# The routing of each batch done inside the pruned attention of the batch after next, with the fallback's products at the end of the attention

**Profiler page.** How to read it: one execution, slowest core, us unless ns; L and a number is a source line. 1 busy time by engine, 2 the same in 40 slices (tenths; PEclk the granted TensorE clock), 3 DMA queues, 4 the chain that set the end, 5 groups by cost and what they waited for, 6 DMA issues and landing times. The chain is left out here.

```text
span 2166.5 us, 28649 instructions
## 1 busy us (share of the span) xinstructions
PE 1894.5 (87%) x8625; PEld 1127.3 (52%) x8625; DVE 1284.1 (59%) x3049; ACT 976.7 (45%) x2515; POOL 610.0 (28%) x781
## 2 busy tenths in 40 slices
PE   7794857899899999892896999999879999999997
PEld 5452534454454454441664666565545656566653
DVE  2483436888988989982453112122267677766655
ACT  4232549999999999970232211111123232323220
POOL 2010005556555555551444000100143122211100
PEclk9897988999999999996666899999989999999999
DMA  5522752112112112203422233434321121100000
GB/s 195 233 88 90 248 191 62 56 55 67 58 51 68 59 48 68 64 29 117 164 88 76 97 125 118 150 112 136 105 75 59 35 64 44 26 20 25 10 10 20
DMA packets 166815, 184.31 MB, mean 85 GB/s; under 512 B 19620, under 2 KB 145819, under 8 KB 165696
## 3 DMA queue, kind: packets, MB, share of 16 engines
q1 hardware_dynamic: 159424, 158.57, 22.4%
q0 software_dynamic: 6144, 16.18, 2.4%
q10 hardware_dynamic: 1152, 8.39, 0.9%
HBM read 118.68 MB, written 58.72 MB: 82 GB/s over the span
## 5 line engine op out<-in xcount | busy, mean ns | idle before, releaser
L746 POOL TENSOR_SCALAR xa_probs<-xa_probs,xa_rinv 128x512 f32<-128x512 f32 x512 | 344.6, 692 | 277.7 <-DVE xa_rinv L793 277.1
L764 ACT ACTIVATE xa_probs<-xa_ps_s,xa_nmax 128x512 f32<-128x512 f32 x512 | 355.1, 722 | 35.1 <-DVE xa_nmax L797 31.0
L797 DVE TENSOR_REDUCE xa_nmax<-xa_ps_s 128x2 f32<-128x1024 f32 x256 | 308.5, 1207 | 56.3 <-PE xa_ps_s L906 56.2
L914 PE MATMUL xa_ps_t<-xa_ident,xa_probs 128*128 128x128 f32 x2048 | 307.0, 283 | 15.0 <-POOL xa_probs L746 5.9
L914 PEld LDWEIGHTS xa_ps_t<-xa_ident,xa_probs 128*128 128x128 f32 x2048 | 229.3, 142 | 150.1 <-ACT xa_probT L681 69.3
L681 ACT ACTIVATE xa_probT<-xa_ps_t 128x512 f32<-128x512 f32 x400 | 245.0, 636 | 21.3 <-PE xa_ps_t L914 21.3
L2270 PE MATMUL ta_ps_e<-k_ew,ta_x5T 128*128 128x512 f32 x512 | 240.3, 604 | 1.6 <-DVE ta_acc L2020 1.6
L906 PE MATMUL xa_ps_s<-xa_k,xa_q 96*128 96x512 bf16 x512 | 159.7, 395 | 63.3 <-ACT xa_probs L764 43.9
L2020 DVE SCALAR_TENSOR_TENSOR ta_acc<-ta_ps_e,ta_gate,ta_acc 128x256 f32<-128x256 f32 x256 | 123.5, 482 | 96.5 <-PE ta_ps_e L2270 90.4
L1461 ACT ACTIVATE ex_hid<-ex_ps_g 128x512 f32<-128x512 f32 x64 | 38.3, 598 | 275.8 <-PE ex_ps_u L1563 275.8
L1517 DVE TENSOR_TENSOR ex_hid<-ex_hid,ex_ps_u 128x512 f32<-128x512 f32 x64 | 44.0, 688 | 185.7 <-ACT ex_hid L1461 185.7
(11 more groups left out here) (356 smaller groups left out, 2968.3 us busy)
## 6 DMA issues: line engine op xcount, KB each, us to landing
xa_q<-scratch_qk_parts SPq DMA_DIRECT2D x192, 64.0 KB, 2.2
xa_k<-scratch_qk_parts SPq DMA_DIRECT2D x192, 64.0 KB, 2.2
scratch_buf<-rec_zeros ACTq DMA_DIRECT2D x8, 1024.0 KB, 11.9
k_wg<-in_L_ffn_Wg SPq DMA_DIRECT2D x16, 512.0 KB, 5.7
k_wu<-in_L_ffn_Wu SPq DMA_DIRECT2D x16, 512.0 KB, 6.1
k_wd<-in_L_ffn_Wd SPq DMA_DIRECT2D x16, 512.0 KB, 6.7
ex_xs<-scratch_buf SPq DMA_DIRECT2D x16, 512.0 KB, 4.9
scratch_results<-ex_out SPq DMA_DIRECT2D x16, 512.0 KB, 3.3
```

The costliest lines, as they stand in the source:

```text
L746: ins = pool.tensor_scalar(probs[h % NP][:, t, :], probs[h % NP][:, t, :], rinv[h % 2][:, t:t + 1], 1.0, ALU.mult, ALU.mult)
L764: ins = act.activation(probs[h % NP][:, t, :], ps_s[j][:, t % 2, :], ACT.Exp, bias=nmax[h % 2][:, t:t + 1], accum_out=rsum[h % 2][:, t:t + 1])
L797: dve.tensor_reduce(nmax[h % 2][:, 2 * j:2 * j + 2], ps_s[j][:, :, :], AX.X, ALU.max, negate=True).then_inc(max_up, 1)
L914: ins = pe.transpose(ps_t[t % 2][:, i * P:(i + 1) * P], probs[(h - 2) % NP][:, i, t * P:(t + 1) * P], ident[:, :])
```

**Old kernel.**

| | us |
|---|---|
| time, median of 3 | 2172.56 (2171.55 to 2173.71) |
| profiled execution, its own time | 2168.28 |
| its span | 2166.5 |
| TensorE busy (8625 matmuls) | 1894.5 |
| VectorE busy | 1284.1 |
| ScalarE busy | 976.7 |
| GpSimd busy | 610.0 |

**Reference program.**

```python
# pruned attention, 16 heads of 16
scores = softmax(einsum('bhqd,bhkd->bhqk', q, k) / sqrt(D_K))
col_sum = sum(scores, axis=2)                  # over the queries
_, idx = top_k(col_sum, int(S * 0.9))          # the keys that are kept
out = einsum('bhqk,bhkd->bhqd', scores * mask(idx), v)
x = layernorm(x + out @ Wo.T + bo)
# routing of the experts: top 2 of 8, capacity 1024 rows an expert
h = rms_norm(x)
p = softmax(h @ Wr)
# rows beyond the capacity take the fallback, a small gated product:
fallback = (gelu(n @ fWg) * (n @ fWu)) @ fWd,  n = rms_norm(x) * f_norm
```

**Change tried.** Attention and routing become one stage, with one barrier fewer, and the loop is written out in full: 128 slots, and 48 slots without new scores behind them (64 for GpSimd). The routing of batch b is done in the slots of batch b+2, a piece of it in each slot. The rows are now normalized once, by a factor that holds the layer normalization and the RMS normalization together (the factor of the remainder, `route_s`, carries the correction into the experts' stage). The matrices that count the places are bf16 and their products fewer. The turned rows go to a scratch in HBM; the fallback's eight products read them from there and are done at the slots named in FIRST, at 130 and after. The fallback is stored without the rows that were added to it before. The weights of the later stages now share the room of `probT`, and are loaded when the last groups of heads have been multiplied.

```diff
+def stage_attend_route(nc, a, route_w, route_i, route_s, early, late, k):
     HU = H0 // 2
+    N = B * H0
...
+    BY_VECTOR = ((0, 0), (1, 1), (1, 2), (2, 0), (3, 0), (5, 1), (6, 1))
+    FIRST = (130, 131, 133, 135, 142, 144, 150, 154)
...
+        probT = [room[:, :].rearrange("p (j t s) -> p j t s", t=T, s=S) for room in (early, late)]
...
+        fT = [probs[j // 2][:, 2 * (j % 2):2 * (j % 2) + 2, :] for j in range(4)]
+        act_f = [probs[2][:, u, :] for u in range(2)]
+        fwg, fwu = (probs[2][:, 2, j * 2 * FF:(j + 1) * 2 * FF].rearrange("p (h f) -> p h f", f=FF) for j in range(2))
+        fwd, fn = probs[2][:, 3, 0:D], probs[2][:, 3, D:D + DH]
+        fo = [probs[3][:, 2 * u:2 * u + 2, :].rearrange("p j (t d) -> p (j t) d", d=D) for u in range(2)]
...
+            def load_turned(c):
+                sp.wait_ge(xT_st, 32 * c + 32)
+                wait(sp, gu_up, c - 3)
+                sp.dma_start(fT[c % 4], a["xT"][c]).then_inc(fT_ld[c % 4], 16)
...
+            for b in range(B + 2):
+                if 1 <= b < B:
+                    chunk(4 * b + 1)
+                if 1 <= b <= B:
+                    value(2 * b - 1)
+                if b == B:
+                    sp.wait_ge(t_up, 4 * N)
+                    sp.dma_start(fwg, a["L0_ffn_fWg"].rearrange("(h p) f -> p h f", p=P)).then_inc(f_ld, 16)
+                    sp.dma_start(fwu, a["L0_ffn_fWu"].rearrange("(h p) f -> p h f", p=P)).then_inc(f_ld, 16)
+                    sp.dma_start(fwd, a["L0_ffn_fWd"]).then_inc(f_ld, 16)
+                    with nc.allow_non_contiguous_dma(reason="small weights"):
+                        sp.dma_start(fn, a["L0_ffn_f_norm"].rearrange("(h p) -> p h", p=P)).then_inc(f_ld, 16)
+                    for c in range(4):
+                        load_turned(c)
+                if b >= 2:
+                    store_rows(b - 2)
+                if b < B:
+                    chunk(4 * b + 2)
+                if b >= 2:
+                    store_turned(b - 2, 0)
+                    store_turned(b - 2, 1)
+                if b < B:
+                    chunk(4 * b + 3)
+                    value(2 * b)
+                if 1 <= b <= B:
+                    rows(b - 1)
+                if b < B - 1:
+                    chunk(4 * b + 4)
+                if b == B:
+                    store_fallback(0)
+                    load_turned(4)
+                    store_fallback(1)
+                    load_turned(5)
+                    sp.wait_ge(vals_up, 2 * B - 1)
+                    for m in range(2):
+                        k.load_expert(sp, a, m, k_ld)
+                    store_fallback(2)
+                    load_turned(6)
+                    store_fallback(3)
+                    sp.wait_ge(vals_up, 2 * B)
...
+            def scatter(b, i):
+                n, t = i // T, i % T
+                if i == 0:
+                    pool.wait_ge(ind_up, b + 1)
+                    pool.wait_ge(fin_up, b + 1)
+                    apart(pool, past_pool)
+                pool.indirect_dma_start(out=a["buf"], out_offset=bass.IndirectOffsetOnAxis(ap=pi[b % 2][:, n, t:t + 1], axis=0),
+                                        in_=x_in[b % 2][:, t, :], in_offset=None, bounds_check=E * CAP - 1,
+                                        oob_is_err=False).then_inc(sent[b % 2], 16)
+            for n in range(N + 4 * H0):
+                b, u, h, g = place_of(n)
...
+                if n < N:
+                    pool.wait_ge(rinv_up, n + 1)
+                    apart(pool, past_pool)
                     for t in range(T):
...
+                if n == N + 2:
+                    pool.wait_ge(f_ld, 64)
+                    for w in (fwg, fwu):
+                        for h_ in range(DH):
+                            pool.tensor_scalar(w[:, h_, :], w[:, h_, :], fn[:, h_:h_ + 1], 1.0, ALU.mult, ALU.mult).then_inc(fn_up, 1)
+                i = (n - 2 * H0 - HU - 5) % H0
+                c = (n - 2 * H0 - HU - 5) // H0
+                if 0 <= c < B and i < 2 * T:
+                    scatter(c, i)
...
+            def turned_rows(b, i):
+                act.wait_ge(xt_up, 2 * b + i + 1)
+                wait(act, xT_st, 32 * b + 16 * i)
+                act.activation(xsT[:, :, :, :], ps_x[:, :, :, :], ACT.Copy).then_inc(xsT_up, 1)
+            def gated(c):
+                act.wait_ge(gu_up, c + 1)
+                wait(act, f_up, c - 1)
+                act.activation(act_f[c % 2], ps_s[c % 2][:, 0, :], ACT.Gelu).then_inc(gelu_up, 1)
+            def fallback(c):
+                act.wait_ge(f_up, c + 1)
+                wait(act, fo_st[c % 2], 16 * (c // 2))
+                for j in range(2):
+                    ins = act.activation(fo[c % 2][:, 2 * j:2 * j + 2, :], ps_t[j][:, :].rearrange("p (t d) -> p t d", d=D), ACT.Copy)
+                ins.then_inc(fo_up, 1)
...
+            for n in range(N + 3 * H0):
+                b, u, h, g = place_of(n)
+                copy_tile(act, n, 0)
+                if h == 6 and 2 <= g < 2 * B + 2:
+                    act.wait_ge(vals_up, g - 1)
+                    wait(act, y_up, 2 * (b - 1))
+                    act.activation(oT[:, u, :], ps_v[:, :], ACT.Copy).then_inc(oT_up, 1)
+                exponentials(n, 0)
+                copy_tile(act, n, 1)
+                copy_tile(act, n, 2)
+                exponentials(n, 1)
+                copy_tile(act, n, 3)
+                if 0 <= b - 2 < B:
+                    if (u, h) in ((0, 4), (0, 6)):
+                        turned_rows(b - 2, h // 2 - 2)
+                    if (u, h) == (1, 0):
+                        act.wait_ge(soft_v, b - 1)
+                        act.activation(ex[:, :, :], lg[:, :, :], ACT.Exp).then_inc(soft_s, 1)
+                if n in FIRST:
+                    gated(FIRST.index(n))
+                if n - 1 in FIRST:
+                    fallback(FIRST.index(n - 1))
...
+            def positions(b):
                 dve.wait_ge(pos_up, b + 1)
+                wait(dve, pos_v, b)
+                link(dve.tensor_tensor(pos[:, :, :], ps_p[:, 0:T, :], row(carry[:, :]).to_broadcast([P, T, E]), ALU.add))
...
+            def hidden(c):
+                dve.wait_ge(gelu_up, c + 1)
+                dve.tensor_tensor(act_f[c % 2], act_f[c % 2], ps_s[c % 2][:, 1, :], ALU.mult).then_inc(hid_up, 1)
+            for n in range(N + 3 * H0):
+                b, u, h, g = place_of(n)
+                route = b - 2 if 0 <= b - 2 < B else None
+                maxima(n, 0)
+                reciprocal(n - 1)
+                copy_tile(dve, n, 0)
+                if h == 0 and 2 <= g < 2 * B + 2:
+                    mask_values(g - 2)
+                search(g - 1, h, (0,))
+                maxima(n, 1)
+                copy_tile(dve, n, 1)
+                copy_tile(dve, n, 2)
+                search(g - 1, h, (1, 2, 3) if h == HU - 1 else (1, 2))
+                copy_tile(dve, n, 3)
+                if u == 1 and h in (6, 7) and 0 <= b - 1 < B:
+                    add(b - 1, h - 6)
+                if route is not None:
+                    if u == 0:
+                        if h == 0:
+                            stats(route)
+                        if h == 2:
+                            finish(route)
+                        if h in (5, 7):
+                            logits(route, h // 2 - 2)
+                        if h == 7:
+                            shifted(route)
+                    else:
+                        if h == 0:
+                            shares(route)
+                        if h == 1:
+                            best(route)
+                            chosen(route)
+                        if h == 2:
+                            positions(route)
+                        if h == 3:
+                            places(route)
+                        if h == 4:
+                            slots(route)
+                        if h == 5:
+                            weights(route)
+                if n - 1 in FIRST:
+                    hidden(FIRST.index(n - 1))
...
+            def turn_rows(b, i):
+                pe.wait_ge(fin_up, b + 1)
+                if i == 0:
+                    pe.wait_ge(left_up, min(2 * b + 4, 2 * B))
+                else:
+                    pe.wait_ge(lg_v, 2 * b + 1)
+                for t in range(2):
+                    for h in range(DH):
+                        ins = pe.transpose(ps_x[:, h, t, :], x_in[b % 2][:, 2 * i + t, h * P:(h + 1) * P], ident[:, :])
+                ins.then_inc(xt_up, 1)
+            def logits(b, i):
+                pe.wait_ge(xsT_up, 2 * b + i + 1)
+                for t in range(2):
+                    for h in range(DH):
+                        ins = pe.matmul(ps_l[:, t, :], xsT[:, h, t, :], wr[:, h, :], start=(h == 0), stop=(h == DH - 1))
+                ins.then_inc(lg_up, 1)
+            def positions(b):
+                pe.wait_ge(sel_up, b + 1)
+                pe.wait_ge(vm_up, min(2 * b + 4, 2 * B))
```

(182 more changed lines are left out.)

884 lines of the change are left out of this document (335 added, 549 removed).

**Outcome.** New time over old: 0.9737, so faster.

The changed kernel takes 2113.36 us (median, 2113.01 to 2117.88) against 2172.06 us of the kernel before on the same chip: ratio 0.9737, 95% interval 0.9719 to 0.9755. The span of the profiled execution is 2111.6 us against 2166.5 us.

| stretch | before | after | difference |
|---|---|---|---|
| start to the first exponential of the attention | 327.2 | 328.0 | +0.8 |
| the 128 slots, first exponential to the end of the last | 632.7 | 684.3 | +51.6 |
| from there to the first load of the experts' stage | 231.1 | 121.9 | -109.2 |
| from there to the end | 975.5 | 977.4 | +1.9 |

The account below looks back on a forecast made before the run. No single engine was held to set the attention's pace alone. Removing the 240 us stretch, adding 48 us in the attention and 122 us behind it, saves 70 us, taken as 67: 2105 us, range 2072 to 2143.

Parts of the forecast that it names:

- The term for the slots: Attention slots: routing six batches there adds 7 to 8 us a batch, nearly all VectorE's and TensorE's, 48 us in all.
- The term for the scatters: GpSimd, attention slots and after: a scatter costs 984 ns plus 1.1 us issue, 2.1 us together; the last eight 17 us.
- The term for the tail: Behind the last exponential: drain, part of the fallback, last batch's routing, its scatters, other products and landings, about 122 us added.
- drain, serial routing and scatters: Behind the last exponential: 50 us of drain, 20 us of the last batch's routing, 17 us for its eight scatters.
- The old drain: Attention's finish behind the last exponential, kept from the kernel before and put at 50 us.
- The two ends of the sum: Removed: 240 us, last exponential to experts' full work at about 1200 us; added behind the last exponential: about 122 us.
- The 240 us: From the last exponential, just before 960 us, to the experts' full work at about 1200 us; all counted as removed.
- 240 - 48 - 122: Whole kernel: stretch removed, minus routing added inside the attention, minus work added behind the last exponential; 70 us saved.
- The way to the other side: Attention and tail: no queue slack, each batch costs 19 us, tail 140; 254 against 240, 2187 us; slower given 0.08.

**Why the prediction was right, and which of its terms were wrong.**

**The direction and the size held.** The prediction was 2105 us with a range of 2072 to 2143, a gain of 67 us; the time is 2113.36, a gain of 58.7. It took the gain from one stretch, between the last exponential and the experts, and that is where it is: 231.1 us became 121.9, while the 128 slots of the attention grew by 51.6.

**The main cause.** Routing a batch in a stage of its own took 17.6 us; laid into the slots of the attention it lengthens a batch by 8.6 us (51.6 / 6). Left out in both kernels, the fallback shows how large this is. Without the fallback's products the old kernel took 0.9961 of its time and the changed one 0.9546: 0.0415 x 2173 = 90 us (give or take 7, by the intervals), all from putting the routing beside the attention, with the smaller changes that came along. Of these only the cheaper place counts were run alone; one barrier fewer, the rows normalized once and no longer loaded again were not. With the fallback the gain is 0.0263 x 2173 = 57 us. The missing 33 us are the fallback. Leaving it out saved 8.5 us in the old kernel, whose next limits stood close behind, but 41.5 us in the changed one, by the same ratios; in the profiled execution 44.1 us went from the stretch behind the last slot, where the last batches' search and routing stand behind the fallback in TensorE's queue (VectorE waited 12.3 us there before the last search, and 2.0 without the fallback). So the change is a gain of 90 us and a loss of 33, and the loss is the move of the fallback's products to the end.

**Not the cheaper products, not the unrolling.** With the bf16 place counts alone the old kernel took 0.9966 of its time, 7.4 us less. With its loop written out it took 1.0021, 4.6 us more.

**Why the old stage was slow.** The prediction took the stretch from the trace and did not ask. (Its 19 us for a batch of the old stage were 17.6.) TensorE was busy 36.69 of 40 us in it, and next limits stood close behind. With the fallback's products, TensorE's queue has 17.6 us a batch with hardly a gap. GpSimd's queue of eight scatters with VectorE's chain behind it makes 16.3 us (read from the trace without the fallback). With both out, a serial loop of turning, logits, selection and places makes 16.1. So leaving out the fallback, six batches' scatters, or both gave 0.9961, 0.9992 and 0.9955 of the time. The third loop was not that long before: with the fallback's work gone the granted clock in 1120 to 1160 us fell from 0.67 to 0.50, and the places of a batch took 6.1 us instead of 3.3. At the old kernel's pace for the places this loop would be 16.1 - 2.8, about 13 us, by my estimate. None of these omissions took more than 10 us from the time, nor did the cheaper place counts; the cheaper counts together with a missing fallback or missing scatters were not tried. The Trainium skill (Perfetto Trace Analysis, Identifying the Most-Contended Engine) says that the busy share of matmuls is no good measure of how near TensorE is to its limit. The runs agree in so far as the busy time did not say what less work is worth: with the cheaper place counts it fell by 29.5 us over the stretch, and the stretch by 7.9.

**The term for the slots: 48 us, measured 51.6.** The mechanism was right too: VectorE's own work, put at 7 to 8 us a batch. Over two groups of eight slots, a whole batch, VectorE was busy 7.9 us more than before, and they took 8.0 us more. Without VectorE's operations behind the place counts (and without scatters) the half batch that holds them took 41.8 us instead of 46.5, and VectorE's busy time in it fell from 41.73 to 37.24. By the end of the last exponential that is 25.9 of the 51.6 us; the scatters of six batches are another 5.0. The rest, about 21 us, wasn't taken apart: the turning, the logits, the softmax and the selection are in it, and VectorE's slower normalizing of the rows.

**The term for the scatters was wrong.** The prediction put 2.1 us on a scatter, by adding 1.1 us of issue to its 984 ns. The 1.1 us was a mean over gaps of two kinds: 0.30 between scatters, and some 6 us at the head of each batch, where the queue waited for indices. A scatter takes 1.28 us, eight take 10.2 and not 17. So in the slots a scatter does not "just fit" into the 2.2 us that GpSimd is idle in each head, it leaves 0.9 of them.

**The term for the tail was right by luck.** 122 us were predicted and 121.9 measured. In it the scatters were too large by 7, and the fallback too small: 20 us for its first four products and a share of 15 for the others, against 44.1. The other terms made up for it: without the fallback the stretch took 77.8 us, where drain, serial routing and scatters alone had been put at 87. The old drain itself kept its length: the last rows' statistics began 41.6 us behind the last exponential in the old kernel, 41.2 in the changed one without the fallback, and 68.6 with it. So 27 of the fallback's 44 us fall ahead of that point, in the last search and its products.

**The two ends of the sum did not match.** The 240 us run to the experts' full work at about 1200 us; the 122 held from the last exponential to the experts' first load. Measured to that load, the stretch was 231.1 us (to 1191.0), and 240 - 48 - 122 became 231.1 - 51.6 - 121.9 = 57.6, less 2.7 us elsewhere. Measured to the experts' first product, it was 241.7 us before (to 1201.6) and 130.1 after (to 1142.4). Then 240 was right and the 122 too small by 8. Either way this mismatch is the largest part of the miss of 8 us.

**The way to the other side** that was named, each batch costing its whole 19 us in the slots, would have been 114 us; it was 51.6. The in-order queues lost little by the new waits. In the half batch with the places VectorE stood 2.3 us for the softmax's exponential and 0.8 us for the place counts, but its 3.5 us of waits for scores, which the kernel before had there, were gone: it stood idle 4.8 us in all, against 5.2.

**What to carry to other kernels.**

Where several limits of a stage are nearly equal (here 17.6 and 16.3 us a batch), relieving one engine alone gives little, and it can pay to lay the whole stage beside another. Here it then cost the work of the engine that is fullest there, VectorE, and not the length of its chain. Work that cost little in the old stage can cost its full time elsewhere: before moving it, leave it out in both places and compare (here 8.5 against 41.5 us). And a mean idle time in front of a group is no cost of one instruction until the single gaps have been looked at.

**What the runs showed of the hardware.**

A copy of four elements a partition on VectorE took 1.46 us inside the attention and 0.17 us in the tail. Each of the six slow ones began while GpSimd added the bias to the rows and ended with it; the two quick ones, at 1071.9 and 1116.7 us, had no such addition beside them. Timelines of VectorE and of GpSimd in the changed kernel:

```profile
643.73 1.46 DVE L1184 COPY route_w<-xa_small 128x4 f32<-128x4 f32 x1
```
```profile
642.80 2.36 POOL L927 TENSOR_TENSOR xa_x_in<-xa_x_in,xa_bo 128x1024 f32<-128x1024 f32 x1
```

The addition runs to 645.16, the copy to 645.19; the other small operations around it took 0.16 to 0.19 us. The Trainium skill (SBUF — State Buffer, Who interferes with whom) says that such a copy can take the pair of ports that VectorE shares with GpSimd, and is then blocked until GpSimd's instruction is over. The rows agree. Without the scatters the copy took 1454 ns as well, so the scatters are not what holds it. That it is the addition rests on the times of the eight copies, as no run moved the addition away.

The scatters did slow another operation: VectorE's normalizing of rows (128x256) in the slots had a median of 775 ns with them and of 418 ns without.

The granted clock of TensorE is no fixed price. With the fallback the old routing stage ran at 0.67 in one window of 40 us, a mix of the two levels; without it at 0.50, which is the lower one (1.2 of 2.4 GHz). The same 84 products of the place counts took 256 ns each in the first case, where the clock stood at 1.00 around them, and 361 ns in the second. For a batch's 28 products that is 2.8 us more, and this took back part of what the omission should have saved.
